# Moving the stores of the output tile from SyncE's DMA queue to ScalarE's in an attention and quantised-FFN kernel

## The diff under test

25 of the 31 stores that SyncE issued go to ScalarE: tiles 0 to 7 of the first three batches and tile 0 of the fourth. Each is a wait for `y_done` and a DMA issue in ScalarE's stream. A tile is stored about one slot later in the order of the work: SyncE's line stored tile i - 4 in slot i, ScalarE's stores tile i - 5 at the end of slot i, behind `round_q` of tile i - 2. SyncE keeps the stores of tiles 1 to 6 of the last batch, after its last transpose.

```diff
                                 load_kt(b + 1, n)
-                    if b and s < 2:
-                        store(b - 1, NT - 2 + s)
-                    if s >= 4 and not held(b, s - 4):
-                        store(b, s - 4)
                 if not last:
                     transpose_u(b, NT - 1)
                     transpose_q(b, NT - 2)
-                    store(b, NT - 4)
                     transpose_q(b, NT - 1)
-                    store(b, NT - 3)
                 else:
@@ ScalarE
+            def store(b, i):
+                act.wait_ge(y_done, NT * b + i + 1)
+                act.dma_start(out_rows[:, bass.ds(NT * b + i, 1), :], y[:, i % 4:i % 4 + 1, :]).then_inc(stored[i % 4], 16)
...
                     centre_hi(b, 3)
                     item(b, 6)
+                    store(b - 1, NT - 3)
...
                     split_u(b, 1)
                     item(b, 8)
+                    store(b - 1, NT - 2)
...
                     round_q(b, 0)
                     centre_hi(b, 5)
+                    store(b - 1, NT - 1)
                     keep_z(b, 3)
                     square(b, 3)
...
                         quantise(b, i - 2)
                         round_q(b, i - 2)
+                    if i >= 5 and not held(b, i - 5):
+                        store(b, i - 5)
...
                     round_q(b, NT - 2)
                     centre_hi(b + 1, 1)
+                    store(b, NT - 5)
                     item(b + 1, 2)
                     item(b + 1, 3)
                     quantise(b, NT - 1)
                     round_q(b, NT - 1)
                     item(b + 1, 4)
+                    store(b, NT - 4)
```

## The computation

```python
def xattn(Q, K):                      # no softmax; causal mask
    scores = einsum('btd,bsd->bts', K, K) * tril(ones(L, L))
    return Q + einsum('bts,bsd->btd', scores, Q)

def ffn(x, weight):
    xh = x @ H                        # 512 x 512 Hadamard matrix
    xq = quantize_4bit_per_row(xh)    # scale = max|row| / 7, round, clip
    wq = ternary_per_row(weight)      # scale = mean|row|
    return einsum('bsi,oi->bso', xq, wq)

x = x + xattn(layernorm(x), ctx)
x = x + ffn(layernorm(x), weight)
```

## The kernel as it stood

| what | before |
|---|---|
| median of 3 executions | 276.71 us (276.58 to 278.36) |
| the profiled execution: time, span | 278.8 us, 276.2 us |
| TensorE busy | 266.0 us (96%), granted clock 0.999 |
| VectorE, ScalarE, GpSimd busy | 206.3, 182.2, 159.0 us |
| share of TensorE in the chain that ended last | 86% |
| `qt<-q` transposes on SyncE's queue | 30, median 2.4 us from issue to landing |
| `ut<-uh` transposes on SyncE's queue | 31, median 3.9 us |
| stores of `y` on SyncE's queue | 31 of 256 KB, median 2.7 us |
| stores of `y` on ScalarE's queue | 2 of 128 KB (the last tile) |

### One profiled run, no edit

The page is one execution under the profiler, slowest core; times in us unless marked ns, Lnnn a source line. Parts: engine busy times, 40 slices in busy tenths (PEclk is TensorE's granted clock), DMA queues, the critical chain, the costliest instruction groups (busy, mean ns, idle before and its releaser), DMA issues.

```text
span 276.2 us, 4591 instructions
## 1 busy us (share of the span) xinstructions
PE 266.0 (96%) x1429; PEld 209.3 (76%) x1429; DVE 206.3 (75%) x430; ACT 182.2 (66%) x323; POOL 159.0 (58%) x317
## 2 busy tenths in 40 slices
PE   7999999999999999999999999999979999999983
PEld 4878897677787887777778888667758788778741
DVE  2888998796876778797878767777686676774495
ACT  3668889767458448977656557868743854976550
POOL 0576994866875353497693464296586525441165
PEclk9999999999999999999999999999999999999999
DMA  6990589357635964455752991655742223235526
GB/s 217 367 378 19 142 200 166 76 117 195 136 96 148 230 215 95 99 133 150 139 149 81 247 285 22 130 137 135 169 126 66 79 56 77 57 61 115 96 63 222
DMA packets 66168, 39.30 MB, mean 142 GB/s; under 512 B 52832, under 2 KB 53472, under 8 KB 66144
## 3 DMA queue, kind: packets, MB, share of 16 engines
q1 hardware_dynamic: 65424, 38.35, 54.9%
q10 hardware_dynamic: 720, 0.66, 0.7%
HBM read 18.02 MB, written 8.39 MB: 96 GB/s over the span
## 4 chain that ended last, share of the span: by engine, by line
PE 86%; DMA 3%; issue 3%; ACT 2%; POOL 2%; DVE 2%; POOLq 0%; ACTq 0%
PE ps_att L433 33%; PE ps_item L393 31%; PE ps_had L458 8%; PE ps_ffn L480 8%; DMA qt<-q 3%; POOL y L1104 2%; PE ps_had L393 2%; PE ps_ffn L401 1%; PE ps_item L409 1%; ACT v L637 1%; PE ps_item L416 1%; PE ps_item L414 1%; ACT q L647 1%; ACT z L613 1%; POOLq L85 0%
## 5 line engine op out<-in xcount | busy, mean ns | idle before, releaser
L433 PE MATMUL ps_att<-x_hi,a_hi 128*128 128x512 f32 x144 | 58.5, 407 | 0.6 <-issue 0.6
L433 PE MATMUL ps_att<-x_hi,a_lo 128*128 128x512 f32 x144 | 57.7, 401 | 0.0
L1096 POOL TENSOR_SCALAR z_var<-z_sq 128x1 f32<-128x1 f32 x32 | 6.8, 213 | 87.1 <-ACT junk L617 86.7
L433 PE MATMUL ps_att<-x_lo,a_hi 128*128 128x512 f32 x144 | 56.8, 395 | 0.0
L601 ACT ACTIVATE a_hi<-ps_item,rstd 128x512 fp32r<-128x512 f32 (+3 forms) x46 | 26.3, 577 | 40.8 <-DVE ps_item L810 31.7
L1104 POOL TENSOR_TENSOR y<-y,z 128x512 f32<-128x512 f32 x31 | 42.5, 1373 | 2.1 <-DVE y L893 1.9
L393 PE MATMUL ps_item<-kt_hi 128*128 128x512 f32 (+3 forms) x172 | 40.7, 358 | 0.0
L393 PE MATMUL ps_item<-kt_hi,kt_lo 128*128 128x512 f32 (+3 forms) x172 | 37.6, 340 | 0.0
L393 PE MATMUL ps_item<-kt_lo,kt_hi 128*128 128x512 f32 (+3 forms) x172 | 37.5, 340 | 0.0
L817 DVE SCALAR_TENSOR_TENSOR a_lo<-ps_item,rstd,a_hi 128x512 fp32r<-128x512 f32 (+3 forms) x46 | 27.8, 609 | 10.7 <-ACT a_hi L601 10.4
L458 PE MATMUL ps_had<-had_h,ut 128*128 128x256 f16 x256 | 33.5, 274 | 0.6 <-issue 0.6
(11 more groups left out here) (83 smaller groups left out, 467.4 us busy)
## 6 DMA issues: line engine op xcount, KB each, us to landing
kt_raw<-ctx_dram SPq DMA_DIRECT2D x32, 256.0 KB, 5.1
x_raw<-x_dram SPq DMA_DIRECT2D x31, 256.0 KB, 3.3
out_dram<-y SPq DMA_DIRECT2D x31, 256.0 KB, 2.7
w_raw<-weight_dram SPq DMA_DIRECT2D x4, 256.0 KB, 7.4
ut<-uh SPq DMA_TRANSPOSE x31, 3.9
qt<-q SPq DMA_TRANSPOSE x30, 2.4
x_raw<-x_dram ACTq DMA_DIRECT2D x1, 256.0 KB, 3.6
out_dram<-y ACTq DMA_DIRECT2D x2, 128.0 KB, 1.9
```

The lines of the kernel that those rows point to most:

```text
L433: last = nc.tensor.matmul(ps_att[i % 2][:], l[:, at:at + P], r[:, j, :], start=(n == 0), stop=(n == 3 * i + 2))
L1096: nc.gpsimd.tensor_scalar(z_var[:, at], z_sq[:, at], 1.0 / (D * LIFT * LIFT), EPS / (LIFT * LIFT), ALU.mult, ALU.add).then_inc(z_var_done, 1)
```

## Expected

TensorE was taken to bound the kernel where the change acts. From 276.7 us, 1 us came off for third-batch waits and 1.3 us was added for new short waits: 277.0 us, range 274.4 to 280.4.

## Timing with the edit

Change in run time: +0.36%.

| what | before | after |
|---|---|---|
| median of 20 executions each | 277.03 us (276.02 to 278.81) | 278.21 us (276.54 to 279.60) |
| ratio after to before | | 1.0036, 95% interval 1.0019 to 1.0054 |
| profiled execution: time, span | 278.8, 276.2 us | 278.98, 276.2 us |

The time is the same within 1%, with a small loss of about 1 us that the interval keeps apart from zero. The two profiled executions have equal spans, because the one of before was among the longest of its kernel (278.8 against a median of 277.03 us). The traces therefore show what moved, but not the microsecond itself.

What follows compares the result with a forecast made beforehand.

Steps and rivals of the forecast that it cites:

- The ceiling: TensorE's idle time in the third batch, 67.00 - 64.88 = 2.1 us, so the change could win about 2 us at most.
- the 1 us that the sum takes off: Third batch: TensorE's waits for late transposes of q partly go, taking 1 us off 276.7 us.
- the 1.3 us that the sum adds: Other batches: short new waits of TensorE, with q perhaps 0.4 us later in slots 3 to 5, adding 1.3 us.
- the way to the slower side: Store behind round_q delays tile 5's q transpose to 4.3 us in three batches, some 1.5 us each: 280.5 us; slower chance 0.22.
- The two effects: Third batch's waits partly going, 1 us less, against short waits appearing in the others, 1.3 us more; expected to cancel.
- The band: Whole kernel: time within 1% of the kernel before, given a chance of 0.65.
- both of its terms: The forecast's minus 1 us for third-batch waits partly going and plus 1.3 us for short waits in other batches.
- the plus: The 1.3 us added for short waits appearing in the batches other than the third.

## Afterwards

### Why the prediction was right, and where its reasons were not

The main cause of the outcome, a time that is the same within 1%: the idle time of TensorE that the change could have won is not made by the stores, and their issues cost ScalarE nothing. Moving the stores left the idle time where it was: the third batch kept 1.70 of its 2.12 us of it, at the same two tiles of q, whose transposes landed after 4.27 and 4.34 us before and 4.05 and 4.14 us after, against 2.4 us undisturbed. What the long transfers share is an instruction fetch of TensorE, a packet of 16 KB that takes about 1 us in the DMA engines: each of the seven transposes of q above 3 us, four before and three after, had one start while it was in flight.

That a fetch makes such a wait is shown with plain copies in place of the transposes (the transposition left out). There a run in which only 54 instructions were added to TensorE's start, at work that it did anyhow, moved the fetches: both waits for q of tile 1, in the second and third batch, went, and the time went from 276.39 to 275.41 us with the stores on SyncE, and from 276.14 to 275.03 us with them on ScalarE. Cutting the data of 25 stores to an eighth changed 276.39 to 276.31 us and left the waits. For the kernels with the transposes it is argued from the places of the fetches, and not shown by a run. Most of the idle time rests on that: 1.53 of the 2.12 us, and 1.33 of the 1.70, came at tile 5 of the third batch, where q's copy took 2.3 to 2.4 us in every run with copies, even in the one where a fetch met it shortly before its end. Whether the transposition has a part in that wait is open.

Point by point:

- *TensorE bounds the kernel, and at most about 2 us can be won.* The first half was right: it was busy for 64.22 of 64.70 us in the second batch after and for 65.30 of 67.00 in the third. The ceiling was not tested, as nothing was won.
- *SyncE had issued the two late transposes as soon as q was ready, so the stores could only have weighed on them in the DMA engines.* The first half was right; the second failed: with the data of 25 stores cut to an eighth (and plain copies in place of the transposes) the transfers of q for tile 1 still took 4.09 and 4.15 us. It left out the instruction fetches, which the profile lists as a DMA queue of their own. Of the 1 us that the sum takes off for waits that partly go, the trace shows 2.12 - 1.70 = 0.42 us.
- *25 issues of 0.41 us on ScalarE, mostly in gaps, some making q 0.4 us later.* The effect failed, and the size was a little too large. An issue took 0.34 us, and all 25 ran under the activation ahead of them: that activation and the next started 0.63 us apart with a store between them and without. q was not later: in the second batch it was transposed at 110.93 us for tile 1, against 111.12 before (the trace after runs 0.2 us ahead from the first batch on). Of the 1.3 us that the sum adds, the trace shows one wait of 0.48 us, for a transpose of u with a fetch inside.
- *A store right behind `round_q` draws out q's transpose (also the way to the slower side, with tile 5 late in three batches).* It did not: q's transposes landed after a median of 2.4 us, before and after, and each one above 3 us held a fetch. Tile 5 was late in the third batch alone, as before. The sum of that way does not come out either: three times 1.5 us on 276.7 makes 281.2 us and not 280.5.
- *The two effects cancel, 277.0 us, within 1%.* The band was right; the median came out at 278.21 us, against 277.03 for the kernel before in the same comparison. That the sum came near is in part luck: both of its terms were about two and a half times what the traces show, and the plus came from another cause than ScalarE.

What stays open is the last microsecond, the loss that the ratio of 1.0036 (1.0019 to 1.0054) shows. The issues on ScalarE, the lateness of the stores and their data do not explain it by themselves: the runs with plain copies had all three and showed no loss, with the stores on ScalarE 0.3 and 0.4 us below those with the stores on SyncE, which is within the noise. So the loss was seen only with the transposes in place. Two things in the traces may be part of it: the longest transpose of u, at the start of a batch beside the loads of kt, grew from 7.2 to 9.0 us with the stores on a second queue (the copies' longest went from 5.8 to 5.1), though it still landed 2.7 us before its use; and in the second batch the fetch came 2.4 us sooner and met u's transpose for tile 2, a wait of 0.5 us. Neither was separated by a run, since none was made with the transposes, and one trace of each kernel cannot show a mean over executions.

The Trainium skill ("DMA: Bandwidth & Descriptors", Rules for kernel authors) says that spreading DMAs over several issuing engines gives no bandwidth and only saves the issuing engine's time. The case agrees as far as it goes: SyncE issued u's transpose for tile 3 of the second batch at 112.83 instead of 114.20 us, and the kernel was not faster for it.

### What to carry to other kernels

When a transfer is late although its issue was not, look at the packets of all queues in its window, the instruction queue included, before blaming the other data. Here TensorE, with 1429 products and as many weight loads, fetched its stream in 11 packets through the same DMA engines as the data. A transfer that has less to spare than such a meeting can cost (here up to 2.1 us) needs either more time in hand or a stream in which the fetch falls elsewhere, and a few instructions added where the engine waits anyhow can move it; the fetch may then meet another transfer, as it did here with a smaller wait. A DMA issue placed behind an activation can be free for ScalarE, as all 25 were here, so count it only where the timeline shows a gap.

### What was not expected of the hardware

A single fetch packet of 16 KB takes about 5.5% of the DMA engines' time in its microsecond. Yet a transfer that is spread over all of them landed up to 2.1 us later when it met one: transposes of q took up to 4.47 us instead of 2.4, and plain copies up to 4.23 us instead of 2.27. Not every meeting cost as much: one copy that met a fetch shortly before its end took 2.44 us. The Trainium skill ("Runtime: NRT & Kernel Launch", Instruction fetch mechanics) says that instructions are fetched in blocks of 16 KiB by a DMA queue of the sequencer's own, at a cost that is mostly hidden. The traces agree on the size (q8 moved 11 packets and 0.18 MB in either kernel with transposes); the cost was not hidden here: in the run with plain copies TensorE's products stood idle for 0.7 us at two meetings, and moving the fetches took 1.0 us off 276.4.
